# Value products of a sequence merged into one run, the last stage's first block moved to place 36, gate weight tiles narrowed in the first stage, and a split of the exponent work for two sequences

## What was changed

- Value products: the transposes of a sequence's four groups run at places 8, 8, 10, 10 of the sequence, and the value products in one run at place 12 (for the first two sequences three groups at place 11 and one at 12). `attT` has a buffer for each group; `products_done` counts sequences instead of groups.
- First block: its eight pairs start at places 36, 40, ..., 64 instead of 44, 47, ..., 65; later pairs keep their places. Ten idle matmuls before it become four. The first sequence's tail runs two places later.
- Exponents: for groups 2 and 3 of sequences 0 and 1 VectorE adds the negated maximum to the scores, ScalarE takes one exponent of 512 elements a partition without sums, and VectorE sums them.
- Mean of squares: VectorE adds the two halves of a block's squares, and TensorE runs two matmuls instead of four in the program.
- Gate weight tiles: all 32 are loaded and narrowed to bf16 in `stage_a`, two a sequence, and kept in `wb_gate`; `stage_b` loads and narrows only the 16 projection tiles and takes sizes and signs of gate tiles from the bf16 copy.

```diff
...
                 for j in range(1, UNROLL):
...
+                for n in range(2):
+                    load_gate_tile(g, sp, n)
...
+                    for n in (0, 1):
+                        if there(p, i + 1):
+                            load_gate_tile(g, sp, 2 * (UNROLL * p + i + 1) + n)
...
+                sp.wait_ge(g.narrowed, E)
+                for j in (0, 2):
+                    load_proj_tile(g, sp, 0, j)
...
+                def narrow_tile(n):
+                    act.wait_ge(g.raw_in[n % RAW], 16 * (n // RAW + 1))
+                    nc.scalar.copy(g.wb_gate[:, n], g.raw[n % RAW][:]).then_inc(g.narrowed, 1)
...
+                    for n in (0, 1):
+                        narrow_tile(2 * (UNROLL * p + i) + n)
...
+    g.wb_gate, g.narrowed = g.sb(own, "wb_gate", [P, g.E, g.D], BF16), g.sem("narrowed")
...
-def load_tile(g, sp, p, j, proj):
...
-    slot = 2 + (j % UNROLL) // 2 if proj else j % 2
-    if proj:
-        src = g.fpr_d.rearrange("(i r q) h -> i q r h", r=2, q=P)[(j % UNROLL) // 2][:, :, bass.ts(p + j // UNROLL, 2 * P)]
-        dst = g.raw[slot][:].rearrange("q (r h) -> q r h", r=2)
-    else:
-        src, dst = g.fgu_d[bass.ts(UNROLL * p + j, P), :], g.raw[slot][:]
-    sp.dma_start(dst, src).then_inc(g.raw_in[slot], 16)
+RAW = 4
...
+def load_proj_tile(g, sp, p, j):
...
+    slot = 2 + (j % UNROLL) // 2
+    src = g.fpr_d.rearrange("(i r q) h -> i q r h", r=2, q=P)[(j % UNROLL) // 2][:, :, bass.ts(p + j // UNROLL, 2 * P)]
+    sp.dma_start(g.raw[slot][:].rearrange("q (r h) -> q r h", r=2), src).then_inc(g.raw_in[slot], 16)
...
+def load_gate_tile(g, sp, n):
+    wait_from(sp, g.narrowed, n - RAW + 1)
+    sp.dma_start(g.raw[n % RAW][:], g.fgu_d[bass.ts(n, P), :]).then_inc(g.raw_in[n % RAW], 16)
...
-    elif j < 2:
-        load_tile(g, sp, 0, j, 0)
-    else:
-        load_tile(g, sp, 0, 2 * (j - 2), 1)
...
-    assert FT == E and g.HID == NROUND * 2 * P and D == 4 * P
+    assert FT == E == 2 * g.B and g.HID == NROUND * 2 * P and D == 4 * P
...
-        wb, size, sign = four("q_wb", [P, D], BF16), four("q_size", [P, D], BF16), four("q_sign", [P, D], BF16)
+        wb_proj, size, sign = two("q_wb", [P, D], BF16), four("q_size", [P, D], BF16), four("q_sign", [P, D], BF16)
...
+                self.wb = wb_proj[i // 2][:] if proj else g.wb_gate[:, UNROLL * p + i]
...
                 def load_behind(t):
...
-                    ahead = 4 if t.proj else 2
-                    if there(t.p, t.i + ahead):
+                    if t.proj and there(t.p, t.i + 4):
...
-                        load_tile(g, sp, t.p, t.i + ahead, t.proj)
+                        load_proj_tile(g, sp, t.p, t.i + 4)
...
                 def narrow(t):
...
-                    act.wait_ge(raw_in[t.slot], 16 * (t.use + 1))
...
-                    nc.scalar.copy(wb[t.slot][:], raw[t.slot][:])
-                    nc.scalar.activation(size[t.slot][:], raw[t.slot][:], ACT.Abs)
-                    nc.scalar.activation(sign[t.slot][:], raw[t.slot][:], ACT.Sign).then_inc(wb_ready, 1)
+                    if t.proj:
+                        act.wait_ge(raw_in[t.slot], 16 * (E // RAW + t.use + 1))
+                        nc.scalar.copy(t.wb, raw[t.slot][:])
+                    src = raw[t.slot][:] if t.proj else t.wb
+                    nc.scalar.activation(size[t.slot][:], src, ACT.Abs)
+                    nc.scalar.activation(sign[t.slot][:], src, ACT.Sign).then_inc(wb_ready, 1)
...
                 def quantise(t):
-                    w_, z, sg = wb[t.slot], size[t.slot], sign[t.slot]
+                    w_, z, sg = t.wb, size[t.slot], sign[t.slot]
...
-                    then(dve, nc.vector.tensor_tensor(over[:], step[:], w_[:], ALU.subtract))
+                    then(dve, nc.vector.tensor_tensor(over[:], step[:], w_, ALU.subtract))
...
-                    nc.vector.tensor_tensor(out[t.slot][:], w_[:], over[:], ALU.add).then_inc(out_ready, 1)
+                    nc.vector.tensor_tensor(out[t.slot][:], w_, over[:], ALU.add).then_inc(out_ready, 1)
...
+SHIFTED = 2
...
+    TURN_AT, PRODUCTS_AT = (8, 8, 10, 10), 12
...
-        attT = [two(f"attT_{s}", [P, NC, P]) for s in range(2)]
+        attT_later = sb("attT", [P, RG, NC, P])
+        attT = [X[:, XROWS - RG:].rearrange("p r (c n) -> p r c n", c=NC), attT_later[:]]
...
         def start(b):
...
+        def pair_start(s):
...
+            return FIRST + STEP * s - max(NP - s, 0)
...
         def pair_at(place, offset):
...
-            n = place - FIRST - offset
-            return n // STEP if n % STEP == 0 and 0 <= n < STEP * NB * NP else None
+            return next((s for s in range(NB * NP) if pair_start(s) + offset == place), None)
...
+        def shifted(b, r):
...
+            return b < 2 and r >= SHIFTED
...
         def lates_at(place, offset):
...
+        def tails_at(place, offset):
...
+            return [b for b in range(B) if late(b) + offset + 2 * (b == 0) == place]
...
                 def load_rows(b):
+                    if b == XROWS - RG:
+                        sp.wait_ge(products_done[0], 1)
...
                 def load_ctx(b):
...
-                        sp.wait_ge(products_done[s], RG * (n + 1))
+                        sp.wait_ge(products_done[s], n + 1)
...
+                    if b == 2:
+                        act.wait_ge(inverted[s], n)
...
+                    if shifted(b, r):
+                        nc.scalar.activation(att[s][:, r], att[s][:, r], ACT.Exp).then_inc(exp_done[s], 1)
+                        return
...
                 def keep_products(b):
...
-                    act.wait_ge(products_done[s], RG * (n + 1))
+                    act.wait_ge(products_done[s], n + 1)
...
                     for b in sequences_at(place, 13):
...
-                    for b in lates_at(place, 22):
+                    for b in tails_at(place, 22):
...
-                def products(b, r):
+                def products(b, first, end):
...
-                    pe.wait_ge(attT_kept[s], RG * n + r + 1)
-                    means = sum(FIRST + MEAN_AT + STEP * NP * m < start(b) + 9 for m in range(NB))
-                    if r == 0 and means:
+                    pe.wait_ge(attT_kept[s], RG * n + end)
+                    means = sum(FIRST + MEAN_AT + STEP * NP * m < start(b) + PRODUCTS_AT for m in range(NB))
+                    if means:
...
-                    for c in range(NC):
-                        head = c * RG + r
-                        last = nc.tensor.matmul(outT_bank[s][c * HD:(c + 1) * HD, r, :], ctx[b % CTXS][:, head * HD:(head + 1) * HD],
-                                                attT[s][r % 2][:, c, :], start=True, stop=True)
-                    last.then_inc(products_done[s], 1)
+                    for r in range(first, end):
+                        for c in range(NC):
+                            head = c * RG + r
+                            last = nc.tensor.matmul(outT_bank[s][c * HD:(c + 1) * HD, r, :],
+                                                    ctx[b % CTXS][:, head * HD:(head + 1) * HD],
+                                                    attT[s][:, r, c, :], start=True, stop=True)
+                    if end == RG:
+                        last.then_inc(products_done[s], 1)
...
-                        keep_warm(10, 3)
+                        keep_warm(4, 3)
...
+                    for b in lates_at(place, 17):
+                        turn_products(b)
+                    for b in tails_at(place, 21):
+                        turn_out(b)
                     for b in sequences_at(place, 0):
...
-                    for b in lates_at(place, 17):
-                        turn_products(b)
-                    for b in lates_at(place, 21):
-                        turn_out(b)
                     for b in sequences_at(place, 2):
...
+                    for b in sequences_at(place, PRODUCTS_AT - 1):
+                        if b < 2:
+                            products(b, 0, RG - 1)
+                    for b in sequences_at(place, PRODUCTS_AT):
+                        products(b, RG - 1 if b < 2 else 0, RG)
                     for r in range(RG):
-                        for b in sequences_at(place, 9 + r):
-                            products(b, r)
-                    for r in range(RG):
-                        for b in sequences_at(place, 7 + r):
+                        for b in sequences_at(place, TURN_AT[r]):
...
-                        pe.wait_ge(outT_kept[1], len([b for b in begun if start(b) + 9 < place]))
+                        pe.wait_ge(outT_kept[1], len([b for b in begun if start(b) + PRODUCTS_AT < place]))
                         for t in range(2):
-                            for j in range(PAIR):
-                                last = nc.tensor.matmul(mean_bank[:, t:t + 1], squares[:, j, t * P:(t + 1) * P], ones[:],
-                                                        start=(j == 0), stop=(j == PAIR - 1))
```

(34 more changed lines are left out.)

## What the kernel has to compute

```python
x = x + _L0_xattn_ref(_layernorm(x, axis=-1), ctx_2048, ctx_2048)   # sigmoid scores
x = x + _L0_ffn_ref(_layernorm(x, axis=-1), ...)                    # top-8 routing, 32 experts + 32 empty ones
x = x + _L1_xattn_ref(_layernorm(x, axis=-1), ctx_2048, ctx_2048)   # 16 heads of 32, causal softmax
x = x + _L1_ffn_ref(_layernorm(x, axis=-1), L1_ffn_w_gate_up, L1_ffn_w_proj)

def _mha(q, k, v):
    scores = jnp.einsum('bhqd,bhkd->bhqk', qh, kh) / math.sqrt(hd)
    scores = jnp.where(causal[None, None], scores, jnp.asarray(MASKED_BIAS, scores.dtype))
    attn = jax.nn.softmax(scores, axis=-1)
    out = jnp.einsum('bhqk,bhkd->bhqd', attn, vh)

def ternary_quant(w_fp32, g=GROUP_SIZE):
    w = w_fp32.astype(jnp.bfloat16)
    w_g = w.reshape(-1, g)
    scale = jnp.clip(jnp.mean(jnp.abs(w_g), axis=-1, keepdims=True), 1e-08, None)
    q = jnp.clip(jnp.round(w_g / scale), -1, 1)
    w_hat = (q * scale).reshape(w.shape)
    return w + jax.lax.stop_gradient(w_hat - w)

gate, up = jnp.split(jnp.einsum('bsd,hd->bsh', x, ternary_quant(w_gate_up)), 2, axis=-1)
out = jnp.einsum('bsh,dh->bsd', rms_norm(_silu(gate) * up), ternary_quant(w_proj))
```

## Where the time went without the edit

| what | before |
|---|---|
| median of 3 runs (lowest to highest) | 1001.72 us (1000.63 to 1004.31) |
| profiled execution, its own time | 999.15 us |
| its span | 997.3 us |
| PE busy | 903.6 us, 91% |
| DVE busy | 712.3 us, 71% |
| ACT busy | 526.9 us, 53% |
| POOL busy | 285.7 us, 29% |
| TensorE clock granted, mean | 0.969 |

### Its profile

The page is one execution under the profiler, slowest core; times in us unless marked ns, Lnnn a source line. Parts: engine busy times, 40 slices in busy tenths (PEclk is TensorE's granted clock), DMA queues, the critical chain, the costliest instruction groups (busy, mean ns, idle before and its releaser), DMA issues.

```text
span 997.3 us, 19719 instructions
## 1 busy us (share of the span) xinstructions
PE 903.6 (91%) x6657; PEld 729.0 (73%) x6657; DVE 712.3 (71%) x1634; ACT 526.9 (53%) x1335; POOL 285.7 (29%) x305
## 2 busy tenths in 40 slices
PE   7999896279899998998759999999999999999997
PEld 3455554267678776786648888888888888888996
DVE  3688887667897888875556778767678766677544
ACT  3455544446676667563646454565455565455222
POOL 1101101136776767664337210111100111110000
PEclk9999999589999999999978999999999999999999
DMA  3656672148999999993536002020030201000000
GB/s 130 214 198 228 214 217 91 49 135 265 311 327 267 336 286 335 319 262 51 190 107 231 24 1 85 22 86 22 2 107 2 85 22 34 32 1 23 1 23 21
DMA packets 89881, 133.57 MB, mean 134 GB/s; under 512 B 19542, under 2 KB 31894, under 8 KB 89776
## 3 DMA queue, kind: packets, MB, share of 16 engines
q1 hardware_dynamic: 74688, 121.35, 36.4%
q0 software_dynamic: 14336, 10.05, 5.0%
q10 hardware_dynamic: 752, 0.80, 0.2%
HBM read 112.39 MB, written 44.34 MB: 157 GB/s over the span
## 4 chain that ended last, share of the span: by engine, by line
PE 43%; DVE 5%; DVEq 1%; ACT 1%; issue 1%; DMA 0%; POOL 0%; ACTq 0%
PE psum L1414 22%; PE psum L1443 11%; PE psum L1378 2%; PE psum L1390 2%; PE psum L1368 2%; PE psum L1346 1%; PE psum L1450 1%; DVE att_neg_max L1524 1%; PE psum L1497 1%; PE psum L1400 1%; DVE d_h_lo L1586 1%; DVE o_stat L100 1%; DVE x_rows L1553 1%; DVEq L1552 1%; DVE x_rows L1604 0%
## 5 line engine op out<-in xcount | busy, mean ns | idle before, releaser
L917 PE MATMUL psum<-xT,w_gu 128*128 128x128 f32 x1216 | 146.3, 281 | 6.2 <-issue 4.6
L917 PEld LDWEIGHTS psum<-xT,w_gu 128*128 128x128 f32 x1216 | 141.9, 196 | 10.4 <-issue 10.1
L1414 PE MATMUL psum<-XT,w_gate 128*128 128x256 f32 x1024 | 137.9, 287 | 0.5
L1414 PE MATMUL psum<-XT,w_up 128*128 128x256 f32 x1024 | 135.6, 285 | 0.0
L1414 PEld LDWEIGHTS psum<-XT,w_gate 128*128 128x128 f32 x1024 | 127.0, 190 | 7.2 <-issue 2.6
L1298 ACT ACTIVATE d_gate<-psum 128x512 f32<-128x512 f32 x64 | 38.2, 597 | 172.6 <-PE psum L1414 164.0
L1414 PEld LDWEIGHTS psum<-XT,w_up 128*128 128x128 f32 x1024 | 126.9, 191 | 2.8 <-issue 2.8
L821 POOL DMA_INDIRECT sums<-y,token_of x64 | 106.1, 1658 | 67.4 <-ACT y L884 37.1
L1443 PE MATMUL psum<-w_proj,d_h_lo 128*128 128x512 f32 x256 | 103.7, 405 | 2.6 <-DVE d_h_lo L1586 1.9
L1443 PE MATMUL psum<-w_proj,d_h_hi 128*128 128x512 f32 x256 | 100.5, 393 | 0.0
L1570 DVE SCALAR_TENSOR_TENSOR d_gate<-d_gate,psum 128x512 f32<-128x512 f32 x64 | 43.7, 683 | 75.4 <-ACT d_gate L1298 75.2
(11 more groups left out here) (172 smaller groups left out, 1717.2 us busy)
## 6 DMA issues: line engine op xcount, KB each, us to landing
w_gu<-in_L_ffn_w_gate_up SPq DMA_DIRECT2D x32, 1024.0 KB, 8.7
w_dn<-in_L_ffn_w_down SPq DMA_DIRECT2D x32, 512.0 KB, 5.9
q_raw<-in_L_ffn_w_gate_up SPq DMA_DIRECT2D x32, 256.0 KB, 4.8
X<-in_x SPq DMA_DIRECT2D x16, 256.0 KB, 3.1
ctx<-in_ctx SPq DMA_DIRECT2D x16, 256.0 KB, 3.6
keys<-vT SPq DMA_DIRECT2D x16, 256.0 KB, 2.8
routed_input<-xr SPq DMA_DIRECT2D x16, 256.0 KB, 2.0
sums<-X SPq DMA_DIRECT2D x16, 256.0 KB, 2.5
```

What stands on the lines that cost most here:

```text
L917: last = nc.tensor.matmul(bank[:, f, n * P:(n + 1) * P], w_gu[j % 4][:, c, (f0 + f) * P:(f0 + f + 1) * P], xT[j % 2][:, c, n * P:(n + 1) * ...
L1414: last = nc.tensor.matmul(bank[:, j, :], w[:, PAIR * p + j, c, :], x[:, c, :], start=(c == 0 and k == 0), stop=(c == NC - 1 and k == 1))
```

## Measured

Change in run time: +0.62%.

| | before | after |
|---|---|---|
| median (lowest to highest) | 1001.17 us (1000.2 to 1004.31) | 1007.11 us (1006.19 to 1007.62) |
| ratio, 95% interval | | 1.0062 [1.0043, 1.0082] |
| span of the profiled execution | 997.3 us | 1005.9 us |

A forecast was written before the change was run, and what follows sets the result against it. TensorE was taken to bound the kernel where most of the change acts. Terms 7 + 3 + 2.8 + 4 + 2 + 3 - 3 = 18.8 us from 1001.7, less a little overlap, gave 985 us, between 976 and 996.

The forecast's parts named there:

- The exponent split: Start of last stage, half the heads of two sequences: some 4 us off ScalarE, as much onto VectorE, counted 2 us gained.
- The first block from place 36: Start of last stage: first block's work runs while the third sequence's scores are copied and exponentiated, about 4 us gained.
- The merged products and the mean: Last stage: merging value products gains 7 us over some fourteen sequences; halving the mean's matmuls gains 3 us in eight blocks.
- The idle matmuls: Start of last stage, where TensorE waits: twenty idle matmuls take 4.64 us; twelve go, about 2.8 us gained.
- Weight tiles in the first stage: Narrowing and tile loads leave the expert stage, shortening waits, 3 us gained; they go to the first stage, 3 us lost.
- The rival that was named: First stage's loop takes the two copies a sequence in full, 19 us; ramp and experts give nothing; about 1011 us; slower 0.04.

## Review

### Why the prediction was wrong

**Main cause.** The change made the kernel 6 us slower because two of its parts, counted as gains, each cost 5 us or more at the start of the last stage: the exponent split for the first two sequences, and the spread of the first block over more places. With both undone and the rest kept the kernel took 994.8 us, 0.9937 [0.9919, 0.9956] of before; put alone into the kernel before, the split gave 1.0061 [1.0042, 1.0079] and the spread 1.0052 [1.0020, 1.0084] of it, 11 us together, which with the 6 us gained by the rest is the measured +6 us to about 1 us. Taken out of the whole change, the spread gave back 5 to 6 us and the split 6 to 8 us.

**The exponent split (forecast 2 us gained, measured 6 us lost).** The prediction said that 4 us leave ScalarE, VectorE gets as much, and half may be counted. The failed step is that exchange. ScalarE was the busier engine from 480 to 500 us (15.5 us against 13.8), but TensorE waited for it little: without the split 0.94 and 0.88 us for the first sequence's exponents, with it 0.69 us for a copy there. What VectorE got stood, in program order, ahead of the copies of the first sequence's transposed exponents. TensorE's wait for those was 5.28 us with the split and 0.58 us without. VectorE's busy time in that stretch rose from 13.8 to 16.8 us and ScalarE's fell from 15.5 to 12.9. The second sequence's sum of 1.2 us stood in front of the scaling of its output as well. The longer wait and this sum are 5.9 us; the third sequence's scores began 6.0 us later, 37.8 us after the first's instead of 31.8 without the split. It doesn't hang on the regrouped products: the split alone cost the same. The Trainium skill, "VectorE: DVE Perf Modes", section "Rules for kernel authors", advises to minimise the number of VectorE operations, since the pipeline is emptied after each. No run here can show that reason: three maxima in a row took 1.86 us at about 0.67 us each, so that they began 0.6 us apart, and a subtraction began 0.75 us after its maximum, but there the kernel itself asks for a drain.

**The first block from place 36 (forecast 4 us gained, measured 5 us lost).** The prediction saw that TensorE waits during the third sequence's exponents and put the first pair there. It did get there: 523.6 instead of 528.7 us. The failed step is to count the filled hole and not the ones it opens. The eight pairs were spread, one every 4 places instead of every 3, so each 12 places from 44 to 68 hold three pairs where they held four, beside one sequence. The value products of consecutive sequences mark 12 places. Before (the last of four groups), and after:

```profile
531.33 0.43 PE L1390 MATMUL psum<-attT,c_ctx 128*32 128x128 f32 x8
...
558.61 0.43 PE L1390 MATMUL psum<-attT,c_ctx 128*32 128x128 f32 x8
...
587.75 0.42 PE L1390 MATMUL psum<-attT,c_ctx 128*32 128x128 f32 x8
```
```profile
540.78 1.08 PE L1429 MATMUL psum<-attT,c_ctx 128*32 128x128 f32 x32
...
569.79 1.08 PE L1429 MATMUL psum<-attT,c_ctx 128*32 128x128 f32 x32
...
601.33 1.08 PE L1429 MATMUL psum<-attT,c_ctx 128*32 128x128 f32 x32
```

These are 27.3 and 29.1 us with four pairs, and 29.0 and 31.5 us with three, though a pair is 5.67 us of TensorE's time (958.24 to 963.91 us before, where no sequence runs beside). The table follows the first block from the first sequence's scores to the block's mean, which closes it, in us, in kernels that differ in the block's places alone (in brackets the pairs that start in the twelve places):

| first block's pairs | to place 44 | to place 56 | to place 68 | to the mean |
|---|---|---|---|---|
| all from place 44, every 3 | 54.0 | 28.3 (4) | 29.3 (4) | 10.0 |
| all from place 36, every 4 (the change) | 56.9 | 29.0 (3) | 31.5 (3) | 10.0 |
| two at 36 and 43, the rest as in the first line | 59.2 | 22.1 (2) | 29.3 (4) | 10.0 |

The head start is real: the change does 11.3 us more of pair work (two pairs) by place 44 and needs 2.9 us more for it, 8.4 us gained. But the two stretches behind it should then be 11.3 us shorter, and are 3.0 us longer, 14.3 us lost; the difference is the 5.9 us. The third line shows that a stretch with fewer pairs is not bound to last 29 us: with two pairs less it was 6.2 us shorter. With the pairs every 4 places TensorE waits for VectorE instead. The projection waits for the split hidden values, which VectorE has behind the sequence's scaling and maxima and a sum of squares, and the gate products wait for a sequence's input. Which of these steps would have to move was not tried. PE after:

```profile
555.48 0.80 PE L1484 MATMUL psum<-w_proj,d_h_lo 128*128 128x512 f32 x1 [2.22 <-DVE d_h_lo L1635]
...
584.50 0.50 PE L1484 MATMUL psum<-w_proj,d_h_lo 128*128 128x512 f32 x1 [2.22 <-DVE d_h_lo L1635]
...
595.42 3.20 PE L1455 MATMUL psum<-XT,w_gate 128*128 128x256 f32 x16 [3.10 <-DVE XT L1614]
```

Busy time and granted clock of two 30 us stretches, before and then after (columns: length, PE, PEld, DVE, ACT, POOL, clock, DMA share, GB/s):

```profile
545.00:575.00 30.00, 29.02 (x252) 25.43 (x251) 22.64 (x37) 15.91 (x50) 8.23 (x10) 1.00 0.17 63
575.00:605.00 30.00, 29.86 (x260) 26.31 (x259) 21.21 (x40) 16.28 (x52) 4.24 (x7) 1.00 0.00 1
```
```profile
545.00:575.00 30.00, 25.93 (x224) 22.96 (x221) 21.09 (x34) 15.62 (x50) 11.25 (x14) 0.94 0.30 105
575.00:605.00 30.00, 24.67 (x192) 22.27 (x194) 17.78 (x33) 14.00 (x47) 3.36 (x6) 0.89 0.06 18
```

The waits come with a second cost: the granted clock is 0.94 and 0.89 there where it was 1.00, that is, TensorE ran a part of each stretch at the lower of its two levels, 1.2 GHz. The first wait, after, in the same columns:

```profile
554.00:556.00 2.00, 0.52 (x1) 0.50 (x2) 1.81 (x4) 1.14 (x4) 0.00 (x0) 0.80 1.03 390
556.00:558.00 2.00, 2.00 (x6) 1.55 (x5) 1.24 (x4) 2.00 (x10) 0.45 (x1) 0.50 0.96 368
558.00:560.00 2.00, 2.00 (x14) 1.73 (x14) 1.86 (x2) 1.57 (x7) 2.00 (x3) 0.85 0.13 44
560.00:562.00 2.00, 2.00 (x20) 2.00 (x19) 2.00 (x3) 0.00 (x0) 1.72 (x2) 1.00 0.00 0
```

TensorE was idle for 2.22 us before 555.48, then the clock was 0.50, and from 560 us it was 1.00 again. The projection that began at 555.48 us took 3.4 us until the next work at 558.86 us; another one, at the full clock from 547.00 us, took 1.84 us. The Trainium skill, "TensorE: Matmul & The Clock Gate", section "Part 1: The HAM clock gate", says that the throttled state is the default and activity releases it; the trace agrees, with 0.50 behind the wait and 1.00 after work without a gap. With only the first two pairs moved, the first pair began 9.3 us sooner than with all back at place 44 and the block ended 1.1 us sooner, at 1001.6 against 1001.2 us for the kernel. So what a head start gains before place 44, the stretches that the pairs came from lose again.

**The merged products and the mean (forecast 10 us, measured about 4).** The work was sized right or nearly so: 0.43 us four times became 1.08 us, the mean 0.95 became 0.50 us, and TensorE's busy time in a block fell by 1.7 us (the transposes, in two runs of two groups instead of four, have a part in it: their busy time fell from 5.0 to 4.1 us a block). The failed step is that TensorE, being busy without a gap, would pass this on in full. A block in the steady part, before and after, and what PE waits for in after's:

```profile
777.29:837.24 59.95, 59.74 (x515) 52.45 (x514) 43.24 (x78) 32.65 (x103) 7.78 (x14) 1.00 0.13 45
```
```profile
669.21:728.69 59.48, 58.07 (x511) 52.55 (x509) 43.59 (x79) 32.64 (x103) 7.75 (x14) 1.00 0.15 45
```
```profile
PE psum L1484 <- DVE d_h_lo L1635: 1.2, 3, 0.6
PE psum L1455 <- DVE XT L1614: 0.3, 1, 0.3
```

Of 1.67 us, 0.47 arrive. The rest are new waits, three of them in a block for the split hidden values. With the spread and the split undone, the seven blocks behind the first took 388.2 us instead of 392.0, which is the 3.8 us measured. Which of the regrouped steps on VectorE makes the hidden values late was not tried alone.

**The idle matmuls (forecast 2.8 us).** With the spread and the split undone the first pair began 2.9 us sooner after the first scores than before (42.2 against 45.1 us), but the block ended only 0.6 us sooner; most of it went into waits within the block. The idle matmuls were not run alone, nor was the first sequence's tail, which runs two places later, so that these and the products' new places may each have a part in it.

**Weight tiles in the first stage (forecast 3 us lost there and 3 us gained among the experts).** Over eight profiles, three kernels with the tiles as before and five with them as after, the experts began 0.7 us later in the mean (205.24 against 204.57 us) and took 2.6 us less (254.7 against 257.3 us). The gain was nearly as forecast and the loss smaller. These 1.9 us, the 3.8 us of the seven blocks and the 0.6 us of the first one make up the 6 us that the rest of the change gained.

The rival that was named, the two copies of each sequence standing in the first stage's loop in full for 19 us, did not happen. The prediction had no rival in which the ramp itself gets slower.

### What to carry to other kernels

In a pipeline written as a fixed order of places, moving independent work forward also takes it away from where it was: a filled hole counts only as far as the periods that the work came from get shorter by it, so look for the waits that will stand there. An exchange of work between two engines is not priced by their busy sums, but by which instruction of the receiving engine stands behind the added ones and who waits for it. And a TensorE that is busy without a gap may be so by a hair: count what it will wait for once it has less to do.

### What the runs showed of the hardware

Thirty-two matmuls on quarter-columns of the array (128 rows by 32 columns) took 1.08 us in one run and 4 x 0.43 us in groups of eight with other work between; the instruction behind them began 1.01 us after the one run and 0.36 us after a group had begun. After waits of 2.2 and 3.1 us in a stretch that was otherwise full, the granted clock was 0.50 for a while: eight projection matmuls took 3.4 instead of 1.84 us, so that a wait of 2.2 us cost 3.8 us in all.
